# Scores of the second mixer from split queries and turned tokens, and one turned copy fewer

**Profile.** How to read it: one execution, slowest core, us unless ns; L and a number is a source line. 1 busy time by engine, 2 the same in 40 slices (tenths; PEclk the granted TensorE clock), 3 DMA queues, 4 the chain that set the end, 5 groups by cost and what they waited for, 6 DMA issues and landing times. The chain is left out here.

```text
span 2197.3 us, 34584 instructions
## 1 busy us (share of the span) xinstructions
PE 1743.9 (79%) x9155; PEld 1385.2 (63%) x9156; DVE 1522.4 (69%) x2887; ACT 959.1 (44%) x1867; POOL 1110.5 (51%) x806
## 2 busy tenths in 40 slices
PE   4899889247999999999999798687841159999990
PEld 4566565126888888888888455464521158888880
DVE  5466776664777787777887323978879657777774
ACT  4355362221444444434444323535333147777773
POOL 1000624553677777777687200025447647777761
PEclk9898999666999999999999898888875579999995
DMA  6011011024777787888887511021010269999867
GB/s 262 1 39 58 20 58 39 1 78 150 202 201 191 197 233 201 209 211 216 205 244 163 189 44 38 23 74 58 1 58 1 91 205 260 258 254 255 255 156 251
DMA packets 134248, 310.14 MB, mean 141 GB/s; under 512 B 30632, under 2 KB 31240, under 8 KB 132520
## 3 DMA queue, kind: packets, MB, share of 16 engines
q1 hardware_dynamic: 68728, 196.24, 25.7%
q0 software_dynamic: 63168, 108.89, 24.6%
q10 hardware_dynamic: 2288, 4.29, 0.5%
HBM read 234.48 MB, written 93.16 MB: 149 GB/s over the span
## 5 line engine op out<-in xcount | busy, mean ns | idle before, releaser
L98 POOL DMA_INDIRECT tab_rows<-pair,slot x256 | 312.6, 1221 | 487.0 <-DVEq L751 314.6
L1253 POOL DMA_INDIRECT xg<-x_rows,ids x167 | 211.3, 1265 | 65.6 <-issue 42.6
L90 PE MATMUL gu<-wgu_h,xgT_h 128*128 x648 | 234.5, 362 | 6.9 <-DVE xgT_l L1429 4.1
L90 PE MATMUL gu<-wgu_l,xgT_h 128*128 x648 | 220.2, 340 | 0.0
L90 PE MATMUL gu<-wgu_h,xgT_l 128*128 x648 | 219.1, 338 | 0.0
L1262 POOL DMA_INDIRECT odd_rows<-ysb,ids x80 | 149.0, 1862 | 76.0 <-DMA odd_rows<-ysb,ids 41.5
L1262 POOL DMA_INDIRECT acc_rows<-ysb,ids x80 | 141.6, 1769 | 67.6 <-DMA acc_rows<-ysb,ids 33.1
L1309 ACT ACTIVATE ysb<-yp,wts 128x512 f32<-128x512 f32 x160 | 110.2, 688 | 144.0 <-PE yp L1536 112.3
L90 PE MATMUL guk<-xgT_hk,wgu_hk 128*128 128x192 f32 x576 | 161.2, 280 | 0.0
L1429 DVE TENSOR_TENSOR xgT_l<-tpx,xgT_h 128x512 fp32r<-128x512 f32 x163 | 112.3, 689 | 68.5 <-ACT xgT_h L1295 62.9
L1299 ACT ACTIVATE sg<-gu 128x192 f32<-128x192 f32 x162 | 53.6, 331 | 240.2 <-PE gu L90 214.8
(11 more groups left out here) (498 smaller groups left out, 5067.8 us busy)
## 6 DMA issues: line engine op xcount, KB each, us to landing
wgu_sb<-in_wgu SPq DMA_DIRECT2D x64, 768.0 KB
wgu_sbk<-in_wgu SPq DMA_DIRECT2D x48, 768.0 KB
wd_sb<-in_wd SPq DMA_DIRECT2D x64, 256.0 KB
wd_sbk<-in_wd SPq DMA_DIRECT2D x48, 256.0 KB
ct<-in_ctxT SPq DMA_DIRECT2D x8, 1024.0 KB
wd_sb<-in_wd SPq DMA_DIRECT2D x64, 128.0 KB
wd_sbk<-in_wd SPq DMA_DIRECT2D x48, 128.0 KB
odd_rows<-zero SPq DMA_DIRECT2D x1, 4352.0 KB, 15.3
```

What stands on the lines that cost most here:

```text
L90: i = nc.tensor.matmul(out, left(k), right(k), start=(start and k == 0 and m == 0), stop=(k == ops - 1 and m == 2))
L98: nc.gpsimd.indirect_dma_start(out=tab, out_offset=bass.IndirectOffsetOnAxis(ap=s["slot"][:, n:n + 1].bitcast(U32), axis=0), in_=s["pair"] ...
L1253: nc.gpsimd.indirect_dma_start(out=xg[:, t % G, :], out_offset=None, in_=x, in_offset=bass.IndirectOffsetOnAxis(ap=ids[:, t:t + 1].bitcast ...
```

**Starting point.**

| | us |
|---|---|
| median of 3 runs | 2210.6 |
| lowest, highest | 2210.19, 2221.14 |
| the profiled execution's own span | 2197.3 |
| TensorE matmul busy | 1743.9 (79%) |
| VectorE busy | 1522.4 (69%) |
| ScalarE busy | 959.1 (44%) |

**Task.**

```python
def _L1_attn_ref(hidden_states, w_qkv, b_qkv, w_out, b_out):
    scaling = jnp.sqrt(jnp.asarray(Hc, hidden_states.dtype))
    qkv = jnp.einsum('bsh,oh->bso', hidden_states, w_qkv) + b_qkv
    q, k, v = jnp.split(qkv, 3, axis=-1)
    scores = jnp.einsum('bqh,bkh->bqk', q, k) / scaling
    probs = jax.nn.softmax(scores, axis=-1)
    context = jnp.einsum('bqk,bkh->bqh', probs, v)
    return jnp.einsum('bsh,oh->bso', context, w_out) + b_out

x = _layernorm(x + _L0_attn_ref(x, ...))
x = _layernorm(x + _L0_xattn_ref(x, ctx_2048))
x = _layernorm(x + _L0_ffn_ref(x, ...))                   # 64 experts
x = _layernorm(x + _L1_attn_ref(x, ...))                  # second mixer
x = _layernorm(x + _L1_xattn_ref(..., x, ctx_2048))       # second mixer (scan)
x = _layernorm(x + _L1_ffn_ref(x, ...))                   # router in the second mixer, 48 experts after it
```

**Change tried.** In the second mixer the queries are kept as an upper and a lower float32r part, the lower one made by VectorE (`split_q`) out of the product's bank. The scores are three float32r products for each chunk instead of one plain float32 product. The turned x3 is kept only in its two parts: ScalarE makes one copy instead of two, VectorE takes the lower part from the bank itself, and TensorE's third and fourth turned chunks wait for that. The row sums, still plain float32, run once over each of the two parts. The turned probabilities lie in x5's buffer instead of that of the queries. The second half of `split_q` stands inside the routing of the batch before.

```diff
--- before.py
+++ after.py
@@ -1894,13 +1894,12 @@
         x3 = sb("x3", [P, BT, D])
         xT_h = sb("xT3_h", [P, KC, S], F32R)
         xT_l = sb("xT3_l", [P, KC, S], F32R)
-        qT = sb("qT3", [P, KC, S])
-        xTr = sb("xT3", [P, KC, S])
+        qT_h = sb("qT3_h", [P, KC, S], F32R)
+        qT_l = sb("qT3_l", [P, KC, S], F32R)
         v = sb("v3", [P, BT, D])
         res = sb("res3", [P, BT, D])
         mx = sb("mx", [P, BT])
         sums = sb("sums", [P, BT])
-        pT = qT
 
         x4 = sb("x4", [P, BT, D])
         kk = sb("kk", [P, KC, S])
@@ -1914,7 +1913,7 @@
         inv = kk
         zero, bout = kk[:, 0, :], v[:, 0, :]
         o2n, o2ni = ee[:, 0, 0:EOLD], ee[:, 1, 0:EOLD].bitcast(I32)
-        x5, x5T = aa, ee
+        x5, x5T, pT = aa, ee, aa
         hotold = a2[:, :, :].rearrange("p k n -> p (k n)").bitcast(BF16)[:, 0:BT * TOPK * EOLD].rearrange("p (e n) -> p e n", n=BT * TOPK)
         hot = a2[:, :, :].rearrange("p k n -> p (k n)").bitcast(BF16)[:, 0:BT * TOPK * E1].rearrange("p (e n) -> p e n", n=BT * TOPK)
         halves = [e2[:, :, :].rearrange("p k n -> p (k n)").bitcast(BF16)[:, lo:lo + BT * TOPK * w].rearrange("p (e n) -> p e n", e=w)
@@ -1956,7 +1955,8 @@
         s_xTe = sem("x3T_upper")
         s_xTs = s["split"]
         s_qp = sem("q_product3")
-        s_qe = sem("q_ready3")
+        s_qe = sem("q_upper3")
+        s_ql = sem("q_lower3")
         s_vp = sem("v_product")
         s_ve = sem("v_ready")
         s_sp = sem("scores_product")
@@ -2093,7 +2093,7 @@
 
             def biased(a, n):
                 act.wait_ge(s_qp, a * KC + n + 1)
-                nc.scalar.activation(qT[:, n, :], mm[:, n, :], ACT.Identity, bias=cg[:, n:n + 1]).then_inc(s_qe, 1)
+                nc.scalar.activation(qT_h[:, n, :], mm[:, n, :], ACT.Identity, bias=cg[:, n:n + 1]).then_inc(s_qe, 1)
 
             def row_terms(a):
                 act.wait_ge(s_r, a + 1)
@@ -2102,7 +2102,6 @@
             def transposed(a):
                 for kc in range(KC):
                     act.wait_ge(s_xT, a * KC + kc + 1)
-                    nc.scalar.copy(xTr[:, kc, :], tp[:, kc % 2, :]).then_inc(s_xTe, 1)
                     nc.scalar.copy(xT_h[:, kc, :], tp[:, kc % 2, :]).then_inc(s_xTe, 1)
 
             def kept(a):
@@ -2150,6 +2149,8 @@
                     for j in range(BT):
                         act.wait_ge(s_vp, a * BT + j + 1)
                         nc.scalar.copy(v[:, j, :], mm[:, j, :]).then_inc(s_ve, 1)
+                    if b is not None:
+                        act.wait_ge(s_x5f, b + (B + 1))
                     for k in range(BT):
                         act.wait_ge(s_pT, a * BT + k + 1)
                         nc.scalar.copy(pT[:, k, :], tp[:, k % 2, :]).then_inc(s_pTe, 1)
@@ -2163,7 +2164,7 @@
                     root(0, a + 1)
                     normed(0, c_n1, a + 1, B, x3, x3, s_x3)
                     transposed(a + 1)
-                if b is not None:
+                if b is not None and a is None:
                     act.wait_ge(s_x5f, b + (B + 1))
                 if b is not None and a is not None:
                     root(2, b)
@@ -2254,8 +2255,14 @@
 
             def split_xT(a):
                 for kc in range(KC):
-                    dve.wait_ge(s_xTe, a * 2 * KC + 2 * kc + 2)
-                    nc.vector.tensor_tensor(xT_l[:, kc, :], xTr[:, kc, :], xT_h[:, kc, :].bitcast(F32), ALU.subtract).then_inc(s_xTs, 1)
+                    dve.wait_ge(s_xTe, a * KC + kc + 1)
+                    nc.vector.tensor_tensor(xT_l[:, kc, :], tp[:, kc % 2, :], xT_h[:, kc, :].bitcast(F32), ALU.subtract).then_inc(s_xTs, 1)
+
+            def split_q(a, ns):
+                for n in ns:
+                    dve.wait_ge(s_qe, a * KC + n + 1)
+                    nc.vector.scalar_tensor_tensor(qT_l[:, n, :], mm[:, n, :], cg[:, n:n + 1], qT_h[:, n, :].bitcast(F32),
+                                                   ALU.add, ALU.subtract).then_inc(s_ql, 1)
 
             def score_max(a):
 
@@ -2377,6 +2384,7 @@
                 dve.sem_inc(s_exin, 1)
                 c.done(nc.vector.tensor_copy(e816[:, rows], e8[:, js[0]:js[-1] + 1, :].rearrange("p j k -> p (j k)")))
                 c.wait()
+                yield
                 nr = nj * TOPK
                 old = hotold[:, :, at:at + nr]
                 c.done(nc.vector.tensor_tensor(old, iota16[:, :, 0:nr], e816[:, rows].unsqueeze(1).to_broadcast([P, EOLD, nr]), ALU.is_equal))
@@ -2523,6 +2531,7 @@
             norm1(0, True)
             split_folded(7, lambda ic: mm[:, ic, :], 0, -SCALE)
             split_xT(0)
+            split_q(0, range(KC))
             dve.wait_ge(s_w, 16 * NW)
             nc.vector.tensor_copy(o2n[:, :], o2ni[:, :]).then_inc(s_dset, 1)
             dve.wait_ge(s_dset, KC + 4)
@@ -2563,11 +2572,18 @@
                     norm3(b)
                 if a is not None:
                     norm2(a)
+                if more:
+                    split_q(a + 1, range(KC // 2))
                 if b is not None and a is not None:
                     routing = route(b)
                     next(routing)
+                    next(routing)
+                    if more:
+                        split_q(a + 1, range(KC // 2, KC))
                     next(routing, None)
                     slots(b)
+                elif more:
+                    split_q(a + 1, range(KC // 2, KC))
 
             batches(dve, step)
             drained()
@@ -2593,7 +2609,7 @@
                 pe.wait_ge(s_x3, a * BT + BT)
                 for k in range(KC):
                     if k >= 2:
-                        pe.wait_ge(s_xTe, a * 2 * KC + 2 * k - 2)
+                        pe.wait_ge(s_xTs, a * KC + (B * KC + k - 1))
                     for j in range(BT):
                         i = nc.tensor.transpose(tp[:, k % 2, j * P:(j + 1) * P], x3[:, j, k * P:(k + 1) * P], ident[:, :])
                     i.then_inc(s_xT, 1)
@@ -2617,18 +2633,17 @@
             def row_sums(a):
                 for j in range(BT):
                     for kc in range(KC):
-                        i = nc.tensor.matmul(tp[:, 0, j:j + 1], xTr[:, kc, j * P:(j + 1) * P], cg[:, KC + kc:KC + kc + 1],
-                                             start=(kc == 0), stop=(kc == KC - 1))
+                        for m, part in enumerate((xT_h, xT_l)):
+                            i = nc.tensor.matmul(tp[:, 0, j:j + 1], part[:, kc, j * P:(j + 1) * P].bitcast(F32), cg[:, KC + kc:KC + kc + 1],
+                                                 start=(kc == 0 and m == 0), stop=(kc == KC - 1 and m == 1))
                 i.then_inc(s_r, 1)
 
             def scores(a, js):
 
-                pe.wait_ge(s_qe, a * KC + KC)
+                pe.wait_ge(s_ql, a * KC + KC)
                 for j in js:
-                    for k in range(KC):
-                        i = nc.tensor.matmul(mm[:, j, :], qT[:, k, j * P:(j + 1) * P], xTr[:, k, :],
-                                             start=(k == 0), stop=(k == KC - 1))
-                    i.then_inc(s_sp, 1)
+                    split_product(nc, mm[:, j, :], KC, lambda k: qT_h[:, k, j * P:(j + 1) * P], lambda k: qT_l[:, k, j * P:(j + 1) * P],
+                                  lambda k: xT_h[:, k, :], lambda k: xT_l[:, k, :]).then_inc(s_sp, 1)
 
             def weights_folded():
 
```

**Estimate beforehand.** TensorE was taken to bound the second mixer, with VectorE waiting. About 4 us lost on TensorE, 4 in the routing steps and 1 for the turned x3 made 9, taken as 7: 2217.6 us, range 2208 to 2228.

**Effect.** The kernel now needs 1.1% more time.

| | before | changed |
|---|---|---|
| median, us (4 runs each) | 2214.48 | 2239.27 |
| lowest, highest | 2210.19, 2221.14 | 2232.77, 2246.55 |
| the profiled execution's own span | 2197.3 | 2233.7 |

The ratio is 1.0107, with a 95% interval from 1.0075 to 1.0138, so about 24 us more. The forecast was 2217.6 us with a range up to 2228 us.

The account below looks back on a forecast made before the run.

Parts of the forecast that it names:

- the price of the doubled row sums: Second mixer, TensorE, each of four batches: 32 more records at about 3.7 us, 14.7 us in all, more where the clock falls.
- the step from the sum of 9 down to 7: Whole forecast: the terms sum to 9 us lost, taken as 7 because some of it falls into waits.
- The rival named as strongest: Longer busy stretch keeps TensorE's clock full, halving first scores and turned x4: about 2204 us; faster given 0.06.
- The saving on the scores: Second mixer, TensorE: sixteen products a batch, each 0.17 us shorter as three float32r matmuls: 2.8 us a batch, 11 in all.
- the saving was to find no use beyond the first scores: Two routing steps: positions set the end, 3 us later; twelve products' 2 us saving unused; some 2 us more each, 4 in all.
- The turned x3 going to and fro: Exchange between TensorE, ScalarE and VectorE: three times nearly 1 us, partly hidden, say 1 to 2 us lost.
- ScalarE's dropped copies: ScalarE's copies that the change drops: called off the path, with no time given to them.
- The split of the queries inside the routing: Second split delays the mask by about 4 us, but TensorE arrives later too, so expected hidden.
- 11 saved, less 4 and 1: Terms besides row sums: 11 us saved on scores, 4 lost in the two routing steps, 1 for the turned x3.

**Why the prediction was wrong.**

The main cause of the measured loss is the row sums. The change drops the unsplit turned x3 and so runs them once over each of its two parts, 32 one-column float32 matmuls a batch (64 records of the profile) instead of 16 (32 records), on the engine that sets the step's end. With the row sums put back to 32 records (the lower part left out), and all else of the change kept, the kernel took 0.9979 of the time before (0.9946 to 1.0012) instead of 1.0107 with the whole change. With nothing but the row sums doubled in the kernel before, it took 1.0103 (1.0068 to 1.0137). The mixer, read from its first turned x3 to the start of its last scan, took 413.9 us before and 437.0 us in the changed kernel; with the row sums back at 32 records it took 409.4 us.

**The step that failed: the price of the doubled row sums, put at 14.7 us in all, "more where the clock falls", with no size given to the "more".** The four sets of row sums grew by 26.2 us (15.3 to 41.5). The prediction took the 3.7 us that 32 records had taken at nearly the full clock, and added it once more for each batch. It had the row in which the clock goes from 0.90 to 0.50 right behind the row sums, and left it out of the sum. But the second 32 records are the work that stands there: in one batch of the changed kernel the first 3.3 us of row sums ran at 0.98, and the other 7.4 us at 0.50.

With the same 64 records in two blocks, the second half of the queries between them, each block ran mostly at the full clock, and they took 31.6 us together, so keeping them apart gave back 10 us. Four of the eight blocks took 3.63 us each. An estimate from that: eight blocks wholly at the full clock would take 29.0 us. So the extra records as such cost about 14 us (29.0 - 15.3), close to the 14.7 forecast, and the low clock cost about 12 more (41.5 - 29.0).

The forecast was 7 us more, and the mixer took 23.1 us more. Of these 16 us about 11.5 are the mis-sized term (26.2 - 14.7). Some 2 are the step from the sum of 9 down to 7, which was to stand for work falling into waits. About 3 lie in the rest of the change, which gave 3.1 us in the changed kernel (26.2 - 23.1) instead of 6.

**The rival named as strongest, that the longer busy stretch keeps the clock at full and so halves the turned x4 and the first scores, did not come.** The longer stretch is the one in which the clock fell. Behind it the turned x4 took 5.6 us at 0.50 and the first scores 4.7 us at 0.58; before, it was 5.7 us at 0.50 and 5.2 us at 0.68.

**The saving on the scores, 2.8 us a batch, held, and was a little more.** (With the 0.17 us it was worked out from it would be 2.7.) In the first batch the maxima of 128 rows' scores wait for TensorE. Here are the last two of the four, before and in the changed kernel:

```profile
1275.04 0.69 DVE L2266 TENSOR_REDUCE mx<-mm 128x1 f32<-128x512 f32 x1 [2.43 <-PE mm L2629]
1278.47 0.69 DVE L2266 TENSOR_REDUCE mx<-mm 128x1 f32<-128x512 f32 x1 [2.43 <-PE mm L2629]
```

```profile
1285.50 0.69 DVE L2273 TENSOR_REDUCE mx<-mm 128x1 f32<-128x512 f32 x1 [1.72 <-PE mm L90]
1288.22 0.69 DVE L2273 TENSOR_REDUCE mx<-mm 128x1 f32<-128x512 f32 x1 [1.72 <-PE mm L90]
```

They are 3.43 us apart before and 2.72 us now. For four products that is 0.86 and 0.68 us each, as forecast.

**In the two steps that route, the saving was to find no use beyond the first scores. The rows agree.** With the row sums at 32 records and the rest of the change kept, the maxima again began 0.74 and 0.39 us after VectorE's slots, as before (0.74 and 0.38): the positions set the end, and the other twelve products had slack. These steps were not a little shorter than before, though, but 1.8 and 3.1 us longer. The next paragraph shows where most of that went.

**The turned x3 going to and fro was to cost 1 to 2 us for three steps together. It came at 1.5 and 1.3 us in the two routing steps, and the third time, a batch earlier, it came sooner than before (see below)**, measured in the routing steps from the scan to the last addition to x4 (51.85 and 52.09 us before, 53.32 and 53.35 in the changed kernel). VectorE's timeline of the changed kernel, together with TensorE's and ScalarE's, shows the exchange:

```profile
1535.99 1.28 DVE L2259 TENSOR_TENSOR xT_l<-tp,xT_h 128x512 fp32r<-128x512 f32 x2
...
1536.73 1.97 PE L2614 MATMUL tp<-ident,x 128*128 128x128 f32 x8 [6.84 <-DVE xT_l L2259]
...
1537.88 0.59 ACT L2105 CAST xT_h<-tp 128x512 fp32r<-128x512 f32 x1 [7.32 <-issue]
...
1538.49 0.69 DVE L2259 TENSOR_TENSOR xT_l<-tp,xT_h 128x512 fp32r<-128x512 f32 x1 [1.23 <-ACT xT_h L2105]
```

TensorE stands idle 6.84 us until VectorE, busy with the scan and the residual, has emptied a bank. Of that wait only some 1.3 us were lost to the step. A cost that the prediction didn't have came behind it: the turned x5 and the logits of the second routing step ran at a lower clock. Here are the windows over the logits, of the kernel before and then of the changed kernel, with the share of the DMA engines and GB/s last.

```profile
1531.60:1535.50 3.90, 3.85 (x33) 1.00 0.68 264
```

```profile
1554.60:1560.40 5.80, 5.75 (x33) 0.65 0.31 119
```

This is 1.9 us more for the same 32 records. It is no chance of one execution. In the changed kernel and in the three variants of it the logits of the two routing steps took 5.5 to 6.2 us at 0.60 to 0.67. In the kernel before they took 5.5 us at 0.69 in one of these steps and 3.84 at 1.00 in the other, and with only the row sums doubled 3.84 at 1.00 in both. The longer wait at the turned x3 doesn't explain all of it: the last step turns no x3, and there too the logits took 3.84 us at 1.00 before and 6.1 us at 0.61 in the changed kernel. The cause is open.

**ScalarE's dropped copies were called off the path. In the first part of the mixer, up to the first scan, the turned x3 did come sooner.** With the row sums at 32 records and the rest of the change kept, this part was 10.3 us shorter than before (118.2 against 128.5). Of this, 6.5 us lie in the stretch that holds the scores: from the end of the row sums to the last maximum its two batches took 15.57 and 22.41 us before, and 12.65 and 18.86 us then. The other 3.9 us lie between the turned x3 and the row sums (19.8 to 18.3 and 18.2 to 15.8 us). Here is that stretch in the second batch, the turned x3 and then the queries, before and then with the change kept and the row sums at 32 records:

```profile
1322.82:1328.34 5.52, 2.35 (x17) 1.00 0.00 0
1328.34:1341.01 12.67, 12.67 (x49) 0.87 0.00 0
```

```profile
1344.39:1349.14 4.75, 2.29 (x18) 1.00 0.00 0
1349.14:1360.22 11.08, 11.08 (x48) 1.00 0.00 0
```

The turned x3 took 0.8 us less. It took 4.75 us in all four kernels that have the change and 5.52 us in both that don't; in the first batch it was 5.5 to 6.1 us against 6.9 and 7.1. That the dropped copies did this is argued, as no run undid them alone. The queries' 1.6 us are another matter: they come with the granted clock, 1.00 in place of 0.87, and that gain moves about. In the changed kernel's second batch the queries took 12.43 us at 0.88, and in its first 11.08 us at 1.00.

**Gains and losses outside the row sums came near the forecast by luck:** 4.5 us gained (413.9 - 409.4) where 6 were forecast (11 saved, less 4 and 1). The first part gained 10.3 us, where the two batches' scores were to give 5.6. The three steps behind it lost 5.8 us (1.8, 3.1 and 0.9), where next to nothing was forecast.

**The split of the queries inside the routing was expected hidden, and it was:** with it put behind the mask the kernel took 1.0099 of the time before, against 1.0107. Even with the row sums at 32 records VectorE, with the split inside its routing, still waited 2.01 us for TensorE's positions.

**What to carry to other kernels.**

Dropping a buffer can make a small consumer of it run twice, so price every reader of what is dropped, not only the product that the change is about: here 16 more tiny matmuls for each batch cost more than the 48 wide ones in place of 16 slower ones had won. Price added work at the clock that the profile shows just behind the work that it follows, since that is where it will run. Where a run of tiny matmuls can't be shortened, putting wide ones in its middle is worth a look: here it gave back 10 of the 26 us, in a kernel that leaves out the addition of the two halves.

**What the runs showed of the hardware.**

TensorE's clock fell to 1.2 GHz though the engine had no idle time that the profile counts: 7.40 us busy of 7.40 at a granted clock of 0.50, behind 3.3 us of the same one-column float32 matmuls at 0.98. A record took 0.11 us at 0.98 and 0.21 us at 0.50. Ahead of both stood 5.3 us of wide matmuls at 1.00. It was no fixed number of records after which it fell: in another batch the first 4.0 us of them ran at 1.00. The kernel with only the row sums doubled showed the same fall, 3.0 us at 1.00 and then 7.7 us at 0.52, and with the queries' wide matmuls between the halves the clock was 1.00, 1.00 and 0.84.

The Trainium skill, in "TensorE: Matmul & The Clock Gate", Part 1, says that TensorE's clock has the two levels 1.2 and 2.4 GHz, the lower one being the idle or cold state. The trace agrees on the levels (0.50 and 1.00 of full). It differs on idle: in this case's rows the engine was in the lower state while the profile counted it busy all the time, 7.40 us of 7.40, and the measurement decides.

Three float32r matmuls of 512 columns took less than one plain float32 matmul, 0.68 against 0.86 us, which is why the scores themselves did get faster.
